# Attention of a language-model layer: 32 heads written out in place of a loop over three heads a turn

### What is the reference?

```python
qkv = hidden_states @ w_attn + b_attn
q, k, v = jnp.split(qkv, 3, axis=-1)          # each (B, S, 32 heads, 32)
scores = jnp.einsum('bqhd,bkhd->bhqk', q, k) * SCALE
bias = slopes[:, None, None] * rel[None, :, :]
scores = jnp.where(causal[None, None], scores + bias[None], -jnp.inf)
attn = jax.nn.softmax(scores, axis=-1)
out = jnp.einsum('bhqk,bkhd->bqhd', attn, v).reshape(B, S, HIDDEN)
```

### What was edited?

The loop in `heads` goes; all 32 heads are written out, on each of the five engines. The order of the work, the buffers and what is waited for stay. Head numbers, addresses and the values of the waits become constants. `after_plainly` adds a semaphore increment only behind a wait on a register, so those increments go too.

```diff
         def heads(eng, body):
-            for h in range(2):
-                body(h, h % 3)
-            with eng.Fori(0, (H - 5) // 3) as i:
-                for b in range(3):
-                    body(i * 3 + (2 + b), (2 + b) % 3)
-            for h in range(H - 3, H):
+            for h in range(H):
                 body(h, h % 3)
```

### What did one profiled run look like?

How to read it: one execution, slowest core, us unless ns; L and a number is a source line. 1 busy time by engine, 2 the same in 40 slices (tenths; PEclk the granted TensorE clock), 3 DMA queues, 4 the chain that set the end, 5 groups by cost and what they waited for, 6 DMA issues and landing times. The chain is left out here.

```text
span 2710.9 us, 42747 instructions
## 1 busy us (share of the span) xinstructions
PE 2486.7 (92%) x11776; PEld 1702.7 (63%) x11776; DVE 1801.2 (66%) x3106; ACT 1351.4 (50%) x2944; POOL 476.5 (18%) x433
## 2 busy tenths in 40 slices
PE   7699999999589999999999999999999989998999
PEld 5577777777455555555555555555555547876887
DVE  6722222222289989898989898989898964435544
ACT  2211111111058777787778787878787871102010
POOL 5300000000012122222212221212222223211211
PEclk9999999999779999999999999999999999998999
DMA  5534433433523131212222221213131112112000
GB/s 169 152 126 133 133 118 124 132 126 102 134 51 73 37 73 36 66 43 62 47 52 57 47 62 42 67 37 72 37 72 37 37 39 79 46 40 94 39 31 39
DMA packets 70151, 200.60 MB, mean 74 GB/s; under 512 B 10460, under 2 KB 27868, under 8 KB 63708
## 3 DMA queue, kind: packets, MB, share of 16 engines
q1 hardware_dynamic: 62952, 174.90, 22.9%
q0 software_dynamic: 7040, 24.12, 3.2%
HBM read 122.15 MB, written 76.32 MB: 73 GB/s over the span
## 5 line engine op out<-in xcount | busy, mean ns | idle before, releaser
L922 ACT ACTIVATE pt<-p_t 128x512 f32<-128x512 f32 (+3 forms) x1280 | 696.5, 545 | 300.5 <-PE p_t L1028 165.1
L812 DVE TENSOR_REDUCE top<-p_s 128x1 f32<-128x1024 f32 (+7 forms) x768 | 685.9, 904 | 127.0 <-PE p_s L978 88.3
L927 ACT ACTIVATE pt_h<-p_t 128x512 fp32r<-128x512 f32 (+3 forms) x1152 | 633.9, 550 | 0.0
L872 DVE TENSOR_TENSOR pt_l<-pt,pt_h 128x512 fp32r<-128x512 f32 (+3 forms) x896 | 614.6, 703 | 18.8 <-ACT pt_h L927 12.2
L1025 PE MATMUL p_t<-qs,ks 100*128 100x512 f32 (+3 forms) x1280 | 522.1, 409 | 19.4 <-ACT pt_h L927 15.9
L798 POOL TENSOR_TENSOR pt_l<-pt,pt_h 128x512 fp32r<-128x512 f32 (+2 forms) x256 | 302.7, 1182 | 1196.5 <-ACT pt_h L927 1026.0
L978 PE MATMUL p_s<-ks,qs 100*128 100x512 f32 (+3 forms) x1280 | 421.3, 399 | 72.8 <-DVE top L812 47.3
L1045 PE MATMUL p_o<-pt_h,vs 128*65 128x512 f32 (+3 forms) x1152 | 448.1, 389 | 0.0
L1025 PEld LDWEIGHTS p_t<-qs,ks 100*128 100x128 f32 x1280 | 244.0, 191 | 288.3 <-ACT pt_h L927 199.7
L1047 PE MATMUL p_o<-pt_l,vs 128*65 128x512 f32 (+3 forms) x1152 | 422.1, 367 | 0.0
L99 PE MATMUL p_y<-xh,wq_h 128*128 128x512 f32 x768 | 306.3, 399 | 28.3 <-DVE y L511 18.6
(11 more groups left out here) (158 smaller groups left out, 2999.7 us busy)
## 6 DMA issues: line engine op xcount, KB each, us to landing
v_scratch<-v_out SPq DMA_DIRECT2D x32, 784.0 KB, 3.6
vs<-v_scratch SPq DMA_DIRECT2D x32, 784.0 KB
qs<-qh_scratch SPq DMA_DIRECT2D x64, 256.0 KB
ks<-kh_scratch SPq DMA_DIRECT2D x64, 256.0 KB
wq_raw<-in_w_qkv POOLq DMA_DIRECT2D x24, 512.0 KB, 4.2
h_scratch<-w_row SPq DMA_DIRECT2D x16, 512.0 KB, 4.6
qh_scratch<-y_h SPq DMA_DIRECT2D x32, 256.0 KB, 2.8
ql_scratch<-y_l SPq DMA_DIRECT2D x32, 256.0 KB, 3.3
```

The lines of the kernel that those rows point to most:

```text
L812: dve.tensor_reduce(top[:, t, c // CHUNK:c // CHUNK + 1], p_s[buf][:, 0:width], AX_X, ALU.max).then_inc(item_used, 1)
L872: dve.tensor_tensor(pt_l[r][:, c:], pt[s % plan.RAW][:, c:], wide(pt_h[r][:, c:]), ALU.subtract).then_inc(low_d, 1)
L922: act.activation(pt[s % plan.RAW][:, c:], p_t[s % 2][:, c:], ACT.Exp).then_inc(exp_done, 1)
L927: act.activation(pt_h[r][:, c:], p_t[s % 2][:, c:], ACT.Exp).then_inc(high_made, 1)
```

### What were the times without the change?

| what | value |
|---|---|
| time, median of 3 runs | 2711.47 us (2707.97 to 2712.0) |
| the profiled execution | 2712.7 us, its span 2710.9 us |
| PE (TensorE matmul) busy | 2486.7 us, 92% |
| DVE (VectorE) busy | 1801.2 us, 66% |
| ACT (ScalarE) busy | 1351.4 us, 50% |
| POOL (GpSimd) busy | 476.5 us, 18% |
| mean granted TensorE clock | 0.964 |
| instruction queues q14 and q8 | 126 and 33 packets, 1.03 and 0.54 MB, 0.1% of the DMA engines each |

### What was expected?

The prediction took TensorE to bound attention, with VectorE close behind. From 2711.5 us it subtracted 30 us for loop turns and 1.5 us for constants in the waits, giving 2680 us, range 2664 to 2697 us.

### Did it help?

New time over old: 0.9893, so faster.

With all 32 heads written out the kernel takes 2682.22 us (median of 4 runs, 2678.16 to 2683.63) against 2711.27 us before: a ratio of 0.9893, 95% interval 0.9876 to 0.991. That is 29 us less. The profiled execution took 2683.33 us.

The account below looks back on a forecast made before the run.

Parts of the forecast that it names:

- TensorE bounds attention, and a turn stops it for 1.92 us and then halves its clock.: Attention around 1409 us, at a loop turn: TensorE stands still 1.92 us, then its clock is 0.54 for 7.10 us.
- caught up afterwards: After a loop turn in attention: TensorE waits less for VectorE, recovering part of the stall; 30 us taken in all.
- A turn costs 3.98 us, or 3.4 by another sum; together 30 us.: Attention loop's eight back edges: 3.98 us each makes 31.8 us, a second sum gives 27.6; 30 us taken.
- The turn chosen: Loop turn around 1409 us: recurring matmuls lie 48.77 us apart across it, against 44.79 without a turn.
- The head it was compared with: Attention from 2062.98 to 2107.77 us: a head distance taken as having no turn, 44.79 us.
- The second sum: Attention loop: 26 heads take 1192.1 us against 1164.5 at 44.79 each, so 27.6 us for the turns.
- Constants in the waits save a microsecond or two.: Written-out heads: constants in the waits may save a microsecond or two in all; 1.5 us taken.
- Straight code keeps up: 27 newly written-out heads: expected to run like heads 29 to 31, 209 matmuls in 44 us at full clock.
- the way to the other side: 27 heads: code fetching stalls TensorE about 1.5 us each, some 2.5 with clock falls; 2749 us; slower has chance 0.04.

### Why the forecast of 2680 us was right, and what was off inside it

**Main cause.** The largest part of the 29 us, 12 us by the medians and 17 us by the distances from head to head, came because the back edges of ScalarE's loop went (a back edge is the branch from the end of the loop's body to its start). At each of the eight back edges ScalarE stood idle for 2.2 to 2.5 us before its next exponential instead of 0.18 us, TensorE, which needs that exponential two slots later, stood idle for 1.6 to 1.9 us, and its granted clock then fell to 0.50 for 3.4 to 6.8 us a head. With ScalarE's loop alone cut at a slot where ScalarE waits 2.3 to 2.4 us for TensorE in any case, and all loops kept, the excess of the eight heads with a turn over the 44.94 us of the other heads (measured between two starts of one matmul that recurs every head) fell from 23.5 to 6.4 us, and the kernel took 2699.6 us instead of 2711.7. In the kernel after, with the loop put back on ScalarE alone (2693.3 us), the eight long heads returned, 18.1 us in all; with that loop cut at the idle slot (2676.0 us) they were gone again. By the distances the rest is the 6.4 us that were left of the excess and 6.7 us of work with registers, 0.25 us in every head of the loop.

**"TensorE bounds attention, and a turn stops it for 1.92 us and then halves its clock."** Right. Of the 23.5 us some 14 are idle time: TensorE's waits for the rounded exponential came to 14.2 us in 8 waits inside the loop before and have no row there after. The other 9, by subtraction, come with the stretches of lower clock; the granted clock over attention, from 770 to 2180 us, went from 0.98 to 1.00. The run with the loop on ScalarE alone bears the split out: three of its turns had no fall of the clock and cost 1.5 to 1.6 us for 1.6 us of idle time, and the five with 3.4 us at 0.50 cost 2.5 to 2.95. It also shows that hardly anything of the stall was caught up afterwards, which the prediction had expected. The prediction did not say whose turn it was, and a reader would have taken it for TensorE's. With the loop on TensorE alone (2690.5 us) no head was long where the loop turned.

**"A turn costs 3.98 us, or 3.4 by another sum; together 30 us."** The eight turns measured 23.5 us together, so this term was 6.5 us too high. The turn chosen was one of the dearest: over a head of 44.94 us the eight cost 3.78, 2.29, 2.53, 3.84, 2.45, 2.60, 3.56 and 2.46 us, 23.5 together. The head it was compared with, 44.79 us, lay across the end of the loop and was already half written out. The second sum, 26 heads of the loop against 44.79 us each, 27.6 us, took a part of the gain of every head for the cost of turns.

**"Constants in the waits save a microsecond or two."** The sum took 1.5 us for this term, and it measured 6.7 us, 0.25 us in each of 27 heads. It made up for the turns being cheaper than taken: the mechanism was foreseen, but that the total came within 2 us of the 2682 measured is partly luck. With nine heads in the loop's body instead of three it stayed at 0.25 us a head, so it is not a trace of the turns. It is a balance of opposite parts. With the loop on VectorE alone (2698.5 us) a head takes 0.34 us more than written out, and two 0.25 us waits a head between VectorE's own instructions come with it; on TensorE alone 0.09 us more; on ScalarE alone 0.32 us less. These add up to 0.11, not 0.25, so the parts act on each other. That a head passes sooner when ScalarE loops was not expected. In the trace of the written-out kernel many exponentials have a wait instruction of their own ahead of them, and in the loop a register instruction carries that wait; that this is the reason is argued, no run isolates it.

**"Straight code keeps up, and the way to the other side is that fetching it stalls TensorE."** Straight code kept up: all heads before the last take 44.6 to 44.8 us, under the loads of the next heads too, with the clock at 1.00. The feared fetching cost was real in another place, at back edges. q8, the instruction queue whose count follows TensorE's program in all runs, had 33 packets whenever TensorE looped over three heads, 72 when it was written out, and 87 with nine heads a turn. q14 had 75 packets with all engines but TensorE written out or all of them, 100 with the loop on ScalarE alone, 105 with it on VectorE alone and 126 with all loops. So TensorE's body of three heads was not fetched again at each turn and its turn showed no gap; ScalarE's and VectorE's shorter bodies raised the count, though their programs for attention were less than a third as long as written out, and their turns took time; and TensorE's body of nine heads was fetched again and stopped it for 3.40 and 3.06 us. That the packets are those engines' code is inferred, from how the counts follow the edits and from when the packets ran. In the kernel before q8 moved nothing from 980 to 2100 us, while TensorE went round its body; with nine heads a turn it moved 55 packets from 980 to 2080 us. One of them fell into the first standstill, as the queues from 1260.7 to 1264.1 us show (packets, MB, share of the DMA engines):

```profile
q8 instruction: 1, 0.02, 2.7%
```

The time from an engine's branch to its own next register instruction follows the length of the body, counted in the traces with its waits and register instructions. It was 0.25 to 0.29 us on GpSimd (74 instructions) and 0.27 us on TensorE with three heads (some 1620), but 2.4 to 2.7 us on ScalarE (510), 2.8 to 3.1 us on VectorE (516) and 3.8 and 3.5 us on TensorE with nine heads (some 4800).

The Trainium skill, in "Runtime: NRT & Kernel Launch", section "Instruction fetch mechanics", says that an engine's instruction memory is filled in order in blocks of 256 instructions, that it holds two blocks on most engines and 2048 instructions on TensorE, and that a taken branch to a block outside it waits for a fetch. The runs agree in kind. By the counts above TensorE's two bodies, some 1620 and 4800 instructions, lie on either side of 2048; GpSimd's 74 lie far under 512, VectorE's 516 just over it, and ScalarE's 510 just under it, where a body that does not begin at a block's edge reaches into a third block (this last is argued). An estimate from that page's block of 256 and from the traces: written out, TensorE's attention has 27 x 433 - 1617 = 10074 instructions more than with its loop, 39.4 blocks, and q8 had 39 packets more. No run here shows the size of the memory itself.

### What carries over to other kernels?

A back edge costs what its engine cannot hide. Find for each engine the idle time that it has in every turn anyway, and cut the loop there; engines need not be cut at the same point, and that alone took 12 us off this kernel with no code added. Before crediting a gain to turns, list the distance of one recurring instruction through all turns: it separates what happens at the back edge from what the loop costs in each turn, and shows whether the turn that you looked at is a typical one. And a longer body is not a cheaper loop by rule: nine heads a turn saved six back edges of eight and gained 7 us, not 18, since each remaining turn cost nearly twice as much (5.7 and 5.2 us against 2.9 on average) and two other heads lost 1.2 us each to a fall of the clock.

### What did the runs show of the hardware?

- A turn of ScalarE's loop left 2.22 to 2.54 us between two activations that otherwise lie 0.18 to 0.27 us apart; VectorE's turn, with its loop alone, left 2.29 to 2.59 us where 1.61 to 1.63 us are usual. TensorE's turn left no gap with three heads in the body, and 3.40 and 3.06 us with nine.
- With the loop on TensorE alone an idle time of 0.72 us, which all 27 heads had, was followed in five of them by 3.3 us at a granted clock of 0.51; with 0.53 us of idle time at that place, in the kernel after, the clock stayed at 1.00. Why those five and not the others is open.
- Two nearly equal stalls of TensorE were not equally dear: the head with the one of 1.93 us was 3.84 us longer and the head with the one of 1.76 us 2.45 us. The clock stayed at 0.50 for 6.8 us after the first and for 3.4 us after the second.
- ScalarE looping at the idle slot, with the other engines written out, was the fastest form, 2675.96 us, 6 us under the kernel with everything written out.
